# Post-norm attention and expert layer: value and output weights merged, row maxima and probability copies moved

**Trace summary.** The page is one execution under the profiler, slowest core; times in us unless marked ns, Lnnn a source line. Parts: engine busy times, 40 slices in busy tenths (PEclk is TensorE's granted clock), DMA queues, the critical chain, the costliest instruction groups (busy, mean ns, idle before and its releaser), DMA issues.

```text
span 616.9 us, 16214 instructions
## 1 busy us (share of the span) xinstructions
PE 520.2 (84%) x5136; PEld 409.1 (66%) x5136; DVE 472.4 (77%) x1124; ACT 398.7 (65%) x1692; POOL 384.2 (62%) x522
## 2 busy tenths in 40 slices
PE   0767998988888898988899888899888888988872
PEld 0545876876667776766677666677766676767661
DVE  5955897766898768888678678887689867865587
ACT  7378777776666668665667665666776666576620
POOL 5646677656565676765686555766667556753645
PEclk9989999999999999999999899999999999989998
DMA  6065545432434334243333324342343433230000
GB/s 198 13 119 122 108 78 103 87 62 56 99 75 95 56 57 87 55 94 72 68 64 69 85 54 94 72 86 51 61 87 61 98 72 67 43 70 25 8 14 18
DMA packets 99882, 44.72 MB, mean 72 GB/s; under 512 B 72480, under 2 KB 91552, under 8 KB 99840
## 3 DMA queue, kind: packets, MB, share of 16 engines
q1 hardware_dynamic: 99840, 44.20, 34.6%
HBM read 9.83 MB, written 2.10 MB: 19 GB/s over the span
## 4 chain that ended last, share of the span: by engine, by line
DVE 35%; PE 35%; ACT 15%; issue 10%; POOL 2%; DMA 1%; DVEq 1%; ACTq 0%; SPq 0%; POOLq 0%
DVE prod L760 8%; ACT prob L546 5%; ACT values L573 5%; DVE gsel L800 5%; DVE z L692 5%; DVE gprob L793 5%; PE ps_o L987 4%; PE ps_qk L1010 4%; PE ps_p L950 4%; PE ps_t L931 3%; PE ps_s L915 3%; DVE z L681 3%; PE ps_qk L1012 3%; PE ps_qk L1011 3%; DVE neg_max L824 2%
## 5 line engine op out<-in xcount | busy, mean ns | idle before, releaser
L546 ACT ACTIVATE prob<-ps_s,neg_max 128x80 f32<-128x80 f32 x512 | 159.8, 346 | 101.9 <-DVE neg_max L824 101.9
L760 DVE TENSOR_TENSOR prod<-ps_qk,angle 128x512 f32<-128x512 f32 x248 | 153.1, 680 | 1.6 <-issue 0.8
L468 POOL TENSOR_TENSOR prob_seg<-prob,rden 128x512 f32<-128x512 f32 x64 | 66.7, 1043 | 99.2 <-DVE rden L728 99.0
L573 ACT COPY values<-ps_v 64x256 f32<-64x256 f32 x256 | 93.7, 366 | 43.7 <-PE ps_v L869 40.2
L546 ACT ACTIVATION_READ_ACCUMULATOR prob<-ps_s,neg_max 128x1 f32 x512 | 115.7, 226 | 0.0
L455 POOL TENSOR_TENSOR roped<-prod 128x512 f32<-128x512 f32 x64 | 83.6, 1306 | 47.7 <-DVE prod L760 47.0
L1010 PE MATMUL ps_qk<-xT_hi,wqk_hi 128*128 128x512 f32 x124 | 58.6, 472 | 46.8 <-DVE z L681 32.2
L915 PE MATMUL ps_s<-kbd,qT 128*64 128x160 f32 x1024 | 86.6, 313 | 0.0
L456 POOL TENSOR_TENSOR roped<-prod 128x512 f32<-128x512 f32 x64 | 83.4, 1304 | 0.0
L915 PEld LDWEIGHTS ps_s<-kbd,qT 128*64 128x64 f32 x1024 | 67.0, 141 | 14.8 <-issue 14.2
L987 PEld LDWEIGHTS ps_o<-probT_seg,values 64*64 64x64 f32 x2048 | 64.7, 134 | 15.4 <-issue 11.2
(11 more groups left out here) (114 smaller groups left out, 1072.6 us busy)
## 6 DMA issues: line engine op xcount, KB each, us to landing
kbd<-roped SPq DMA_DIRECT2D x252, 64.0 KB, 2.1
qT<-roped SPq DMA_DIRECT2D x120, 128.0 KB, 2.4
x_in<-in_x SPq DMA_DIRECT2D x8, 256.0 KB, 3.0
x_res<-in_x SPq DMA_DIRECT2D x8, 256.0 KB, 3.4
out_dram<-r_x SPq DMA_DIRECT2D x32, 64.0 KB, 1.6
angle<-in_cos SPq DMA_DIRECT2D x16, 64.0 KB, 2.5
angle<-in_sin SPq DMA_DIRECT2D x16, 64.0 KB, 2.2
qT<-in_wqk SPq DMA_DIRECT2D x2, 256.0 KB, 5.3
```

The costliest lines, as they stand in the source:

```text
L468: pool.tensor_tensor(prob_seg[:, r, :, :], prob[:, r, :, 0:SEG], recip.to_broadcast([P, HALF, SEG]), ALU.mult)
L546: last = nc.scalar.activation(prob[:, r, i, :], score[:, i // 4, i % 4, :], ACT.Exp, bias=neg_max[:, r, i:i + 1], accum_out=den[:, r, i:i ...
L573: last = nc.scalar.copy(values[DH * hp:DH * hp + DH, (u + LEAD_QK) % JOBS, s, :, :].rearrange("p c d -> p (c d)"), ps_v[SEG * s:SEG * s + ...
L760: last = nc.vector.tensor_tensor(prod[:, r, k, :].rearrange("p (t q) -> p t q", q=P), bank[:, part, :].rearrange("p (t q) -> p t q", q=P), ...
```

**Old kernel.**

| what | value |
|---|---|
| median of three runs | 621.06 us |
| span of the profiled execution | 616.9 us |
| PE busy | 520.2 us (84%) |
| DVE busy | 472.4 us (77%) |
| ACT busy | 398.7 us (65%) |
| POOL busy | 384.2 us (62%) |
| chain that ended last | DVE 35%, PE 35%, ACT 15%, issue 10%, POOL 2% |

**Task.**

```python
xn = x * rsqrt(mean(x * x) + 1e-6) * norm_w            # (4, 1024, 128), f32
q, k, v = split(xn @ w_qkv, 3)                          # 16 heads of 64
q, k = rope(q), rope(k)
# segments of 64 tokens; 16 learned keys and values (pm_k, pm_v) precede each
attn = softmax(where(allowed, q_s @ k_s.T * 64 ** -0.5, min))   # 64 x (16 + 64) for each head
out = concat_heads(attn @ v_s) @ w_out + b_out
x = layernorm(x + out)
g = softmax(x @ gate_w + gate_b); w = g * (g >= 0.1); w = w / sum(w)
x = layernorm(x + sum_e w[:, e] * (x @ expert_w[e] + expert_b[e]))   # 8 experts
```

**Patch.** The value weights of each head are multiplied with its output weights once, ahead of the loop, so each token's "value" has 128 columns for each head, not 64, and the product of probabilities and values is already the projected output. The separate output projection, its copy `outT` and the bank `ps_o` are gone. The merged weights are split in a rounded high part and a low part, as the value weights were. The value bank becomes two (`ps_pv`). The row maxima stand between the halves of the rotation. The copies of the transposed probabilities stand between the fourth and the fifth exponential. The transposes of the next group's input move from step 1 to step 2 of a group, and their copy stands behind the exponentials.

```diff
 # TensorE
-                mm(ps_v[:, 0, :], xT_hi[:, tok], wv_hi[:, h, :], start=True, stop=False)
-                mm(ps_v[:, 0, :], xT_hi[:, tok], wv_lo[:, h, :], start=False, stop=False)
-                mm(ps_v[:, 0, :], xT_lo[:, tok], wv_hi[:, h, :], start=False, stop=True).then_inc(v_ready, 1)
+                for hp in range(2):
+                    hi = wz_hi[:, h, hp, :, :].rearrange("p c n -> p (c n)")
+                    lo = wz_lo[:, h, hp, :, :].rearrange("p c n -> p (c n)")
+                    mm(ps_pv[:, hp, :], xT_hi[:, tok], hi, start=True, stop=False)
+                    mm(ps_pv[:, hp, :], xT_hi[:, tok], lo, start=False, stop=False)
+                    last = mm(ps_pv[:, hp, :], xT_lo[:, tok], hi, start=False, stop=True)
+                last.then_inc(pv_ready, 1)
+            def transpose_x(g):
+                pe.wait_ge(xn_done, JOBS * (g + 2))
+                for t in range(TILES):
+                    last = nc.tensor.transpose(ps_pv[:, 1, P * t:P * t + P], x_in[:, t, :], ident_sb[:, :])
+                last.then_inc(xT_ready, JOBS)
...
+                p = n - 2
+                if inside(p):
...
+                    for s in range(SEGS):
+                        rows = slice(SEG * s, SEG * s + SEG)
+                        mm(ps_p[rows, 0, P * t:P * t + P], probT_pm[:, rows], pmv_out[:, h, :],
+                           start=h == 0 and t == 0, stop=False, skip_group_check=True)
+                    for c in range(CH):
+                        for s in range(SEGS):
+                            rows = slice(SEG * s, SEG * s + SEG)
+                            last = mm(ps_p[rows, 0, P * t:P * t + P], probT_seg[:, c, rows],
+                                      values[:, (u - 2) % JOBS, s, c, :], start=False, stop=h == 1 and c == CH - 1,
+                                      skip_group_check=True)
+                    last.then_inc(p_ready, 1)
                 if inside(n - 1):
                     r = (u - 1) % 2
...
-                p = n - 3
-                if inside(p):
...
-                    for c in range(CH):
-                        last = mm(dst, outT[:, (u - 3) % 2, c, :], wout_sb[:, CH * h + c, :], start=False,
-                                  stop=h == 1 and c == CH - 1, skip_group_check=True)
-                    last.then_inc(p_ready, 1)
+                if u == 2 and inside(g, GROUPS) and inside(g + 1, GROUPS):
+                    transpose_x(g)
...
-                    for c in range(CH):
-                        for s in range(SEGS):
-                            for hp in range(2):
-                                rows = slice(DH * hp, DH * hp + DH)
-                                last = mm(ps_o[rows, 0, P * c + SEG * s:P * c + SEG * s + SEG],
-                                          values[rows, (u - 2) % JOBS, s, c, :],
-                                          probT_seg[rows, u % 2, c, SEG * s:SEG * s + SEG], start=True, stop=True,
-                                          skip_group_check=True)
-                    last.then_inc(o_ready, 1)
 # ScalarE
+            def round_xT(g):
+                act.wait_ge(xT_ready, JOBS * (g + 2))
+                nc.scalar.copy(xT_hi[:, :], ps_pv[:, 1, :]).then_inc(xT_rounded, 1)
+            def exponentials(r, heads):
+                for i in heads:
+                    last = nc.scalar.activation(prob[:, r, i, :], score[:, i // 4, i % 4, :], ACT.Exp,
+                                                bias=neg_max[:, r, i:i + 1], accum_out=den[:, r, i:i + 1])
+                return last
+            def copy_values(v, i, n):
+                act.wait_ge(pv_ready, v + 1)
+                wait(act, p_ready, n - 1)
+                for s in range(SEGS):
+                    for hp in range(2):
+                        last = nc.scalar.copy(
+                            values[SEG * hp:SEG * hp + SEG, i % JOBS, s, :, :].rearrange("p c n -> p (c n)"),
+                            ps_pv[SEG * s:SEG * s + SEG, hp, :])
+                last.then_inc(pv_copied, 1)
-                if u == 2 and inside(g + 1, GROUPS):
-                    act.wait_ge(xT_ready, g + 2)
-                    nc.scalar.copy(xT_hi[:, :], ps_o[:, 0, :]).then_inc(xT_rounded, 1)
+                if inside(n):
+                    act.wait_ge(max_done, n + 1)
+                    wait(act, norm_done, n - 1)
+                    exponentials(u % 2, range(CH))
                 if inside(n - 1):
                     act.wait_ge(t_ready, n)
-                    wait(act, o_ready, n - 2)
-                    nc.scalar.copy(probT_seg[:, (u - 1) % 2, :, :].rearrange("p c q -> p (c q)"), ps_t[:, 0, :])
-                    wait(act, p_ready, n - 4)
-                    nc.scalar.copy(probT_pm[:, (u - 1) % 4, :], ps_v[:, 0, 0:P]).then_inc(t_copied, 1)
+                    wait(act, p_ready, n - 1)
+                    nc.scalar.copy(probT_seg[:, :, :].rearrange("p c q -> p (c q)"), ps_t[:, 0, :])
+                    nc.scalar.copy(probT_pm[:, :], ps_pv[:, 0, 0:P]).then_inc(t_copied, 1)
                 if inside(n):
...
+                    exponentials(u % 2, range(CH, HALF)).then_inc(exp_done, 1)
+                if u == 2 and inside(g, GROUPS) and inside(g + 1, GROUPS):
+                    round_xT(g)
-                if inside(n - 2):
-                    act.wait_ge(o_ready, n - 1)
-                    wait(act, p_ready, n - 3)
-                    nc.scalar.copy(outT[:, u % 2, :, :].rearrange("p c q -> p (c q)"), ps_o[:, 0, :]
-                                   ).then_inc(o_copied, 1)
 # VectorE
+                    rope(m, i, 0)
+                if inside(n):
+                    r = u % 2
+                    dve.wait_ge(s_ready, n + 1)
+                    nc.vector.tensor_reduce(neg_max[:, r, :].rearrange("p (b i) -> p b i", b=2), score, AX.X,
+                                            ALU.max, negate=True).then_inc(max_done, 1)
+                if inside(m):
+                    rope(m, i, 1)
...
-                    nc.vector.tensor_tensor(xT_lo[:, :], ps_o[:, 0, :], xT_hi[:, :].bitcast(F32), ALU.subtract
+                    nc.vector.tensor_tensor(xT_lo[:, :], ps_pv[:, 1, :], xT_hi[:, :].bitcast(F32), ALU.subtract
...
-                if inside(n):
-                    r = u % 2
-                    dve.wait_ge(s_ready, n + 1)
-                    nc.vector.tensor_reduce(neg_max[:, r, :].rearrange("p (b i) -> p b i", b=2), score, AX.X,
-                                            ALU.max, negate=True).then_inc(max_done, 1)
```

More of the change, by code:

```diff
@@ L110, in post_norm_layer @@
         kbd = [sb(f"kbd{h}", [P, CH, 2, TILES * SEGS, KEYS]) for h in range(2)]
-        values = sb("values", [P, JOBS, SEGS, CH, DH])
+        values = sb("values", [P, JOBS, SEGS, CH, DIM])
         wqk_raw = qT[1][:, :, :].rearrange("p a b -> p (a b)")
-        wv_raw = roped[:, 1, :, :].rearrange("p a b -> p (a b)")
+        wvt_raw = values[:, 4, :, :, :].rearrange("p s c n -> p (s c) n")
+        wv_raw = values[:, 7, :, :, :].rearrange("p s c n -> p (s c n)")
+        wz_raw = values[:, 5:7, :, :, :]
         neg_max = sb("neg_max", [P, 2, HALF])
@@ L131, in post_norm_layer @@
         x1 = sb("x1", [P, TILES, DIM])
+        pm_raw = x1[:, :, :].rearrange("p t d -> p (t d)")
+        pmk_sb = pm_raw[:, 0:256].rearrange("p (a b c) -> p a b c", b=2, c=PM)
+        pmv_sb = pm_raw[:, 256:512].rearrange("p (a b) -> p a b", b=2 * PM)
+        bias_part = pm_raw[0:96, :].bitcast(BF16)
         x1T = sb("x1T", [P, P])
@@ L173, in post_norm_layer @@
         w_split = sem("w_split")
-        wv_scaled = sem("wv_scaled")
-        wv_rounded = sem("wv_rounded")
-        wv_split = sem("wv_split")
+        wvt_ready = sem("wvt_ready")
+        wvt_copied = sem("wvt_copied")
+        wz_ready = sem("wz_ready")
+        wz_scaled = sem("wz_scaled")
+        wz_rounded = sem("wz_rounded")
+        wz_split = sem("wz_split")
         exp_rounded = sem("exp_rounded")
@@ L311, in residual, with projected_first, projected @@
         def residual(g, u):
-            group, t = (g, 0) if u == JOBS - 1 else (g - 1, u + 1)
+            group, t = (g, u - 6) if u in (6, 7) else (g - 1, u + 2)
             return (group, t) if t < TILES and inside(group, GROUPS) else None
+        def projected_first(g, u):
+            return [LEAD_QK - 2] if at(g, u, 0, 0) else []
+        def projected(g, u):
+            m = JOBS * g + u + LEAD_QK
+            if at(g, u, 0, 0):
+                return [LEAD_QK - 1, LEAD_QK]
+            if isinstance(g, int) and g < 0:
+                return [m - 2] if m >= 2 else []
+            return [m] if inside(m) else []
         def run(eng, step, first=2):
@@ L334, in _ @@
             sp.dma_start(wqk_raw[:, 0:QUAD], wqk[:, 0:QUAD]).then_inc(ld["wqk0"], 16)
-            sp.dma_start(wv_raw, wv).then_inc(ld["wv"], 16)
+            for h in range(2):
+                pairs = wv_raw[:, HALF * DH * h:HALF * DH * (h + 1)].rearrange("p (c s d) -> p s c d", c=CH, s=2)
```

(137 more changed lines are left out.)

57 lines of the change are left out of this document (19 added, 38 removed).

**After the run.** Slower: a run takes 13.9% more time than it did.

The changed kernel takes 707.18 us (median of three runs, 703.11 to 708.62) against 621.06 us: a ratio of 1.1386, 95% interval 1.1312 to 1.146. That is 86 us slower; the forecast was 643 us, 606 to 663.

What follows compares the result with a forecast made beforehand. The prediction took the loop between TensorE and VectorE as the bound and summed 621 + 14 (value work) + 21 (input hand-over) + 3 (merging weights) - 15 (earlier maxima) = 644 us; it forecast 643 us, 8 in 10 between 606 and 663.

Steps and rivals of the forecast that it cites:

- The loop bounds the kernel: TensorE and VectorE hand a loop to each other in step pairs of about 18.4 us; that, not an engine's total, bounds.
- The extra value work on TensorE's part of the loop: Two value projections added, only one removed product in TensorE's part of the loop: +0.4 us a pair, +14 us over 32.
- The clock: On TensorE, three more value products a step priced at 0.23 us each, 0.7 us; no term for a slower clock.
- The hand-over of the next input: Rounding follows all eight exponentials while TensorE's projection needs it: 3 us of new idle TensorE a group, +21 us over seven.
- The gain on ScalarE: ScalarE waits 101.9 us for maxima, which now come before the gate; where it stood in the loop, 15 us come back.
- The start: Merging the weights at the start of the kernel adds some 3 us.
- The other side: Earlier maxima free ScalarE, TensorE's slack at the weighing hides the input's wait: 603 us; faster by over 0.5% given 0.29.

**Why the prediction was right about the direction and far off in size.**

**The main cause.** The 86 us come from a rounding of the next input that stands too late, from the half clock (1.2 GHz in place of 2.4) that follows TensorE's longer waits, and from twice the value products. With the next input rounded early the kernel took 675.1 us and not 707.2; with unread products that only kept TensorE busy in its waits 671.3 us; with both 651.4 us; with both and three value products a job instead of six 622.3 us, against 622.1 us for the kernel before on the same chip. So the late rounding and the half clock cost 55.8 us together, and the doubled value projection 29.1 us. A longer start of the kernel costs too: about 13 us of it are left in that last kernel, whose steady part is 10 us shorter than before.

**The loop bounds the kernel: right.** The prediction took TensorE's and VectorE's turns, not a total, for the bound. Removing three value products (0.7 us a step at full clock) moved the time by 34.5 us, though TensorE is busy only 77% of the span. (The 18.4 us that the prediction gives a pair are those of the pairs that hand the next input over; the average is 18.0 us, in 24 steady pairs.)

**The extra value work on TensorE's part of the loop: right at full clock.** The forecast was +0.4 us a pair. With the waits filled, so that the clock is 0.98, ordinary pairs take 18.2 us on average, against 17.8 us before (two pairs with half clock left out). The difference is +0.2 us in TensorE's part, from the release of the weighing to the next gate logit (10.5 us against 10.3), and +0.3 us in VectorE's, from there to the next release (7.8 against 7.5), where the prediction saw all of it in TensorE's. As the kernel really ran, those pairs took 19.3 us, and the 1.0 us more came from the clock.

**The clock: the step that failed most.** The prediction priced every product at 0.23 us and put nothing down for a slower clock. The product of attention and values that was removed (1.1 us) stood just ahead of the wait for VectorE's weighing of the expert products and had filled it in part: TensorE waited 1.2 to 1.5 us there before and 2.5 to 3.3 us after. With such waits the granted clock fell to 0.50 in 21 of the 24 steady pairs, and a value product took 0.43 us there. The mean clock went from 0.984 to 0.905. Filling the waits with work that nobody reads brought 35.9 us back. So work removed from a wait gave nothing, and cost the speed of the work behind it, to which the doubled value products belong.

The clock alone does not explain the miss. With the waits filled the kernel still took 671.3 us, above the upper end of the range, 663 us, and 28 us above the forecast. What is left lies in the main in two terms that come below: a credit of 15 us that never came, and a start for which the prediction allowed far too little.

**The hand-over of the next input: mechanism right, size off.** ScalarE now rounds the next group's input behind its eight exponentials, and TensorE's next projection needs it. The forecast was 3 us of idle TensorE a group, 21 us in all. The trace shows 3.5 us in the wait, but the pair became 8.5 us longer in the later groups, in part because the projections behind it ran at half clock for some 5 us. At full clock, with the waits filled, it is 4.8 us longer (23.2 against 18.4). Rounding early gave 32.1 us back.

**The gain on ScalarE: missed.** The prediction credited 15 us for row maxima that come earlier, so that ScalarE waits less for them. ScalarE's wait for them did fall, from 101.9 to 15.7 us, but ScalarE then waited for the values instead (217.3 us, before 40.2 us). With the maxima put back behind the gate, in a kernel with the input rounded early, the time rose by 4.3 us, with intervals that overlap: the ordinary pairs became 11.5 us shorter in all and those that hand the input over 13.8 us longer. So nothing clear of noise can be credited to the move.

**The start: far too small.** The forecast for merging the weights was 3 us, and 6 us more for the two hand-overs in that stretch. The first gate logit comes 26.0 us later, and with the waits filled still 23.1 us later. The two hand-overs are part of it: TensorE waits 3.2 and 3.4 us in them. With the input rounded early, the waits filled and three value products it still comes 12.8 us later. TensorE's first value product waits 4.88 us for the low part of the merged weights, where it waited 0.92 us before, and starts 8.8 us later:

```profile
22.53 0.50 PE L867 MATMUL ps_v<-wv_hi,xT_hi 128*128 128x512 f32 x1 [0.92 <-DVE wv_lo L614]
```

```profile
31.31 0.70 PE L892 MATMUL ps_pv<-wz_hi,xT_hi 128*128 128x512 f32 x1 [4.88 <-DVE wz_lo L631]
```

In this stretch TensorE also waits 9.1 us for ScalarE's copies of the values, where it waited 3.9 us. How much of the 12.8 us each of these makes was not tested.

**The other side** that the prediction named, 603 us with ScalarE out of the loop and the removed product showing, had no part in it: where the removed product stood in the steps with experts, TensorE was waiting anyway.

**What to carry to other kernels.**

Before work is taken off an engine, look at what it does next: if it then waits for somebody else, nothing is gained, and on TensorE a longer wait can halve the speed of the work behind it. Here waits of 2.5 to 3.7 us in a repeated loop brought the half clock in 21 of 24 pairs, so read the granted clock behind such a wait before pricing the work there, and check that clock first when a busy time rises although instructions fell. A rounding or copy that hands over the next group's input belongs ahead of the engine's long run of independent work, not behind it, even when it is short.

**What the hardware showed that was not expected.**

- Adding 89.5 us of products to TensorE made the kernel 35.9 us faster, since the granted clock rose from 0.905 to 0.98.
- The clock didn't always fall inside the wait: after one that ended at 316.3 us (2.87 us long) TensorE ran at 1.00 until about 318.2 us and at half clock for some 3 us then. With waits of 1.2 to 1.5 us in the kernel before it fell in three of 24 steady pairs (two took 18.9 and 19.0 us, not 17.7 and 17.9; the last took 17.7 us).
- Halves of the array ran beside each other as the scores had suggested: 16 output passes of 128 columns took 1.04 us, against 1.06 us for 8 instructions on the whole array:

```profile
323.09 1.04 PE L969 MATMUL ps_p<-values,probT_seg 128*64 128x128 f32 x16
```
